# Masking three rows of an attention output on VectorE, with two activation tables and new instruction orders, in a fused transformer kernel on eight cores

## The edit

It does five things. (1) Rows 0 to 2: row_out on ScalarE and mask_row on GpSimd go; mask_out(b) on VectorE reads the bank, multiplies by nz and writes u_sb. (2) load_gelu() stands first on ScalarE and load_exp() directly behind tok_gelu(); the later pair of loads goes, so that two table loads are left where there were five. (3) c_nonzero(0) and (1) move from GpSimd to VectorE. (4) ScalarE's queue issues the text of group 0 ahead of the seven taps. (5) The hand-written orders of all engines change, and the numbers of keep_warm with them; gather_h1() stands ahead of all sends. The core of the diff:

```diff
+            gather_h1()
             send_parts(0, 0)
+            send_parts(0, 2)
             send_parts(0, 1)
-            send_parts(0, 2)
+            send_parts(1, 1)
             send_parts(1, 2)
-            send_parts(1, 1)
             send_parts(1, 0)
-            send_parts(2, 2)
             send_parts(2, 1)
             send_parts(2, 0)
+            send_parts(2, 2)
+            send_parts(3, 0)
+            send_parts(3, 2)
             send_parts(3, 1)
-            send_parts(3, 2)
-            send_parts(3, 0)
-            gather_h1()
             send_out(0)
...
-            def mask_row(b):
-                pool.wait_ge(s_uev, b + 1)
-                pool.wait_ge(s_nz, 1)
-                u = u_sb[b % 2][:].rearrange("p (h t o) -> p h t o", h=NE // 2, o=2)
-                pool.tensor_tensor(u, u, nz[:, ROW_ORDER[b], 0:MAIN].unsqueeze(1).unsqueeze(3).broadcast_to([P, NE // 2, MAIN, 2]),
-                                   ALU.mult).then_inc(s_uc, 1)
-
...
             value_ones()
             rs1(1)
             gather4(0)
+            cast_masks()
             value_blocks(0)
             norm1(1)
+            center_weights()
             value_blocks(1)
-            center_weights()
             rs2(0)
...
+            act.dma_start(text[:, group(0), :], txt[:, group(0), :]).then_inc(s_txt[0], 16)
             act.dma_start(tokw_sb[:, 0:TAPS_A, :], tokw[:, 0:TAPS_A, :]).then_inc(s_w_in[0], 16)
-            act.dma_start(text[:, group(0), :], txt[:, group(0), :]).then_inc(s_txt[0], 16)
...
-            def row_out(b):
-                act.wait_ge(s_av, b + 1)
-                if b > 1:
-                    act.wait_ge(s_tT, b - 1)
-                act.activation(u_sb[b % 2][:], banks[4][:, :], ACT.Copy).then_inc(s_uev, 1)
...
+            load_gelu()
             square1(0)
+            tok_gelu()
+            load_exp()
             widen_gmat()
-            tok_gelu()
             turned(0)
             tok_keys()
+            tok_scaled()
             z_out(0)
+            square1(1)
             v_out(0)
-            square1(1)
-            tok_scaled()
             exps(0)
             tok_queries()
...
+            def mask_out(b):
+
+                dve.wait_ge(s_av, b + 1)
+                dve.wait_ge(s_nz, 1)
+                if b > 1:
+                    dve.wait_ge(s_tT, b - 1)
+                dve.tensor_tensor(u_sb[b % 2][:].rearrange("p (h t o) -> p h t o", h=NE // 2, o=2),
+                                  banks[4][:, :].rearrange("p (h t o) -> p h t o", h=NE // 2, o=2),
+                                  nz[:, ROW_ORDER[b], 0:MAIN].unsqueeze(1).unsqueeze(3).broadcast_to([P, NE // 2, MAIN, 2]),
+                                  ALU.mult).then_inc(s_uc, 1)
...
             c_gates1(0)
             c_gates2(0)
-            mask_tail(1)
+            mask_out(2)
             c_mix(0)
+            c_gates1(1)
             c_var1(0)
-            c_gates1(1)
             c_gates2(1)
             c_mix(1)
             mask_half(0)
             c_var1(1)
             mask_half(1)
+            c_nonzero(0)
             c_hidden(0)
             c_gates1(2)
             c_masked(0)
             c_gates2(2)
+            c_nonzero(1)
             c_mix(2)
             c_hidden(1)
+            c_var2(0)
             c_var1(2)
-            c_var2(0)
             c_masked(1)
             c_norm1(2)
             c_var2(1)
...
+            keep_warm(3, banks[6])
+            tokens_down()
             query_key()
-            keep_warm(5, banks[5])
-            tokens_down()
-            keep_warm(3, banks[6])
+            keep_warm(3, banks[5])
             turn_tokens(0)
-            keep_warm(1, banks[6])
             turn_keys()
+            keep_warm(1, banks[5])
             make_z(0)
             make_v(0)
             scores(0)
-            keep_warm(1, banks[6])
+            tok_queries()
             tok_values()
-            tok_queries()
-            keep_warm(5, banks[6])
+            keep_warm(4, banks[6])
             turn(0)
             turn4(0)
             tok_scores(0)
```

More of the change, by code:

```diff
@@ L140, in at @@
         return self.order.index(f"{name}{g}") + 1
-KP = Names("conv late xT v z")
-KA = Names("gelu xTe xTo xTt ze zo v late")
+KP = Names("conv late xT z v")
+KA = Names("gelu xTe xTo xTt ze zo late v")
 KV = Names("ns xc sq var xn")
@@ L1072, in _ @@
             tok_xn2_turned(0)
-            z_out(1)
+            exps(1)
             sx_out(0)
@@ L1079, in _ @@
             mid(0)
-            load_exp()
             mid(1)
+            probs_turned(1)
+            probs_turned4(1)
+            high(2)
             tok_probs(1)
-            high(2)
+            high(3)
+            mid(2)
             values_out()
-            exps(1)
-            mid(2)
             tok_turned(1)
-            load_gelu()
-            probs_turned4(1)
-            high(3)
-            probs_turned(1)
             max_high(0)
+            square2(1)
             max_mid(0)
@@ L1516, in _ @@
             tok_norm2(0)
+            maxima(1)
+            take_rest(0)
             tok_max(1)
-            take_rest(0)
+            take_rest(1)
             low(0)
-            take_rest(1)
-            maxima(1)
+            attended(1)
+            take_rest(2)
             tok_blocks(1)
-            take_rest(2)
+            center2(1)
             row_max(0, 0)
@@ L1552, in _ @@
             row_max(3, 2)
+            mask_out(1)
+            tok_variance2(1)
             max_rest(3)
+            tok_norm2(1)
+            mask_tail(1)
             max_low(3)
@@ L2001, in _ @@
             tok_weigh(0)
-            keep_warm(4, banks[7])
+            make_z(1)
+            ffn_tables()
+            keep_warm(2, banks[5])
+            scores(1)
             make_v(1)
-            make_z(1)
-            keep_warm(2, banks[7])
+            keep_warm(2, banks[4])
             turn2(0)
             tok_turn2(0)
-            keep_warm(1, banks[7])
             heads_of(0)
             tok_heads(0)
-            keep_warm(2, banks[7])
+            turn4(1)
+            keep_warm(1, banks[3])
             project(0)
+            project(1)
             tok_scores(1)
-            project(1)
-            ffn_tables()
             project(2)
-            scores(1)
+            turn(1)
+            project(3)
+            keep_warm(1, banks[3])
+            weigh(1)
             project_values()
             tok_turn(1)
-            project(3)
+            keep_warm(2, banks[5])
+            pass1(0, 0)
+            pass1(0, 1)
             residual_weights()
-            keep_warm(4, banks[5])
-            pass1(0, 0)
-            turn4(1)
-            pass1(0, 1)
-            turn(1)
+            keep_warm(1, banks[5])
             pass1(0, 2)
+            keep_warm(5, banks[5])
+            turn_max(0)
             tok_weigh(1)
-            weigh(1)
-            turn_max(0)
             keep_warm(2, banks[5])
@@ L2039, in _ @@
             pass2(0, 1)
+            pass2(0, 2)
+            keep_warm(1, banks[5])
             turn_max(1)
[L2041 to L2043 removed]
+            pass2(0, 3)
             tail_turn(0)
             pass1(2, 0)
[L2046 removed]
             pass1(2, 1)
+            weigh_b(0)
             pass1(2, 2)
+            tail_weigh(0)
             pass2(1, 0)
[L2050 to L2051 removed]
             pass2(1, 1)
+            turn_out(0)
             pass2(1, 2)
+            pass1(3, 0)
             turn_max(2)
[L2055 removed]
+            tail_scores(1)
             pass2(1, 3)
[L2057 removed]
+            turn2(1)
             pass1(3, 1)
+            pass1(3, 2)
+            tail_turn(1)
             weigh_b(1)
[L2060 removed]
+            tail_weigh(1)
             pass2(2, 0)
[L2062 removed]
             pass2(2, 1)
+            turn_out(1)
             pass2(2, 2)
[L2065 removed]
+            tok_turn2(1)
             pass2(2, 3)
[L2067 to L2068 removed]
             turn_max(3)
+            turn_out(3)
             weigh_b(2)
[L2071 removed]
             residuals()
             turn_out(2)
[L2074 removed]
             pass2(3, 0)
```

142 lines of the change are left out of this document (57 added, 85 removed).

## The program it belongs to

```
h = gelu(einsum('bnk,kd->bnd', unfold(x), weight) + bias)        # 4 tokens
h = concatenate([h, txt], axis=1)                                # 132 tokens of 64
h = h + attn(layernorm(h), Wq, Wk, Wv)                           # softmax(q k) * scale @ v
h = h + ffn(layernorm(h), ...)
# in ffn, with 4 heads of 16 and 4 experts:
sx = einsum('bsh,ndh->bnsd', x, hl_w) + hl_b ;  pad = sx == 0
att = softmax(q[expert] k * sqrt(d) + causal) ;  qkv = att @ v
qkv = where(pad, 0, qkv)                                         # the mask of the change
gs = softmax(gate(out)) ;  mixed = sum over experts of qkv * gs
hn = layernorm(mixed + resid)
hx = relu(where(fx == 0, 0, fx @ fc1)) ;  hx = where(fx == 0, 0, hx @ fc2)
hx = layernorm(hx + fx) ;  out = hx * softmax(hx @ fgate)
```

## The kernel as it stood

| | us |
|---|---|
| median of 3 runs (lowest to highest) | 94.66 (94.23 to 94.8) |
| the profiled execution | 94.78 |
| its span, core 2 | 92.9 |
| its spans, all cores | 89.8 to 92.9 |
| busy of core 2: TensorE, VectorE, ScalarE, GpSimd | 77.9, 51.0, 45.1, 46.8 |

### Its profile

One profiled execution on the slowest core, in us unless ns is written; L12 is line 12 of the kernel. 1 busy time (PEld: TensorE's weight loads), 2 busy tenths in 40 slices (PEclk: granted clock), 3 DMA queues, 4 the chain that ended last, 5 costly groups with the idle time before them and its releaser, 6 DMA issues.

```text
span 92.9 us, 1760 instructions; the slowest of 8 cores (89.8 to 92.9 us)
## 1 busy us (share of the span) xinstructions
PE 77.9 (84%) x591; PEld 45.3 (49%) x596; DVE 51.0 (55%) x161; ACT 45.1 (49%) x133; POOL 46.8 (50%) x87
## 2 busy tenths in 40 slices
PE   4957689799799999994899998999999998999400
PEld 1345246365455877661543544747685444553200
DVE  4804364028710590486356185163797897846971
ACT  0502639941336457944209975858727740403310
POOL 7500430680640099799702734724044457499760
PEclk9999999999999999998556999999999999999955
DMA  2981950000000143433433440000000000000010
GB/s 39 243 218 38 206 167 0 0 7 0 0 4 0 36 97 92 103 81 71 101 89 73 98 99 24 7 0 0 0 7 0 0 0 0 0 0 7 0 42 16
DMA packets 7034, 4.56 MB, mean 49 GB/s; under 512 B 2220, under 2 KB 6761, under 8 KB 7026
## 3 DMA queue, kind: packets, MB, share of 16 engines
q1 hardware_dynamic: 5842, 3.52, 15.9%
q10 hardware_dynamic: 576, 0.62, 2.4%
q0 software_dynamic: 608, 0.31, 1.4%
HBM read 2.11 MB, written 0.14 MB: 24 GB/s over the span
## 4 chain that ended last, share of the span: by engine, by line
PE 31%; POOL 21%; issue 17%; DVE 13%; ACT 7%; SPq 6%; DMA 3%; POOLq 0%; DVEq 0%
POOL rs L599 6%; SPq L527 4%; PE bank L1593 3%; PE bank L1815 3%; PE bank L1838 3%; PE bank L1844 3%; DMA qstack<-parts 3%; PE bank L1897 2%; POOL kstack L694 2%; SPq L529 2%; POOL rstd L599 2%; PE bank L1867 2%; DVE om L1412 2%; PE bank L1819 2%; PE bank L1767 1%
## 5 line engine op out<-in xcount | busy, mean ns | idle before, releaser
L1593 PE MATMUL bank<-idle 128*128 128x512 bf16 x52 | 17.0, 430 | 1.8 <-DVE idle L1162 1.2
L1307 DVE TENSOR_REDUCE mx<-bank 128x4 f32<-128x512 f32 (+1 forms) x12 | 8.0, 688 | 11.1 <-PE bank L1819 11.0
L694 POOL DMA_DIRECT2D kstack<-parts x16 | 8.4, 532 | 6.2 <-ACT parts L957 6.2
L599 POOL TENSOR_TENSOR rs<-var,half_neg 128x8 f32<-128x8 f32 (+1 forms) x6 | 8.6, 1435 | 4.9 <-DVE var L1424 4.2
L599 POOL TENSOR_TENSOR rstd<-var,half_neg 128x4 f32<-128x4 f32 x4 | 4.1, 1030 | 13.1 <-DVE var L1184 9.5
L993 ACT ACTIVATE pT<-bank 128x512 f32<-128x512 f32 x15 | 8.7, 590 | 1.4 <-PE bank L1844 1.3
L1593 PEld LDWEIGHTS bank<-idle 128*128 128x128 bf16 x57 | 5.0, 107 | 6.8 <-issue 3.1
L1815 PE MATMUL bank<-kstack,qstack 96*128 96x64 bf16 (+1 forms) x64 | 5.4, 224 | 1.7 <-DMA qstack<-parts 1.7
L1844 PE MATMUL bank<-qstack,kstack 99*128 99x512 bf16 (+1 forms) x16 | 6.6, 414 | 0.0
L1838 PE MATMUL bank<-masks_sb 128*128 128x512 bf16 x16 | 6.6, 410 | 0.0
L1815 PEld LDWEIGHTS bank<-kstack,qstack 96*128 96x128 bf16 x64 | 4.1, 107 | 4.9 <-DMA qstack<-parts 2.2
(11 more groups left out here) (267 smaller groups left out, 187.1 us busy)
## 6 DMA issues: line engine op xcount, KB each, us to landing
qstack<-parts SPq DMA_DIRECT2D x24, 66.0 KB, 2.5
k<-in_c SPq DMA_DIRECT2D x1, 456.5 KB, 4.9
masks_f<-in_masks SPq DMA_DIRECT2D x1, 266.0 KB, 3.8
kstack<-parts POOLq DMA_DIRECT2D x16, 16.5 KB, 2.3
text<-in_txt ACTq DMA_DIRECT2D x2, 128.0 KB, 6.4
tokw_sb<-in_tokw ACTq DMA_DIRECT2D x1, 224.0 KB, 3.2
tokw_sb<-in_tokw SPq DMA_DIRECT2D x1, 224.0 KB, 6.3
kA<-in_ca SPq DMA_DIRECT2D x1, 152.0 KB, 6.5
```

The source lines that it names most:

```text
L599: return pool.tensor_tensor(rs, var, half_neg[0:rows, 0:n], ALU.pow)
L694: pool.dma_start(kstack[b][in_stack(i)], parts[b][0:P:2, part, QH:PCOLS]).then_inc(keys_in[b], 16)
L1307: dve.tensor_reduce(dst, banks[k % 2][:, :].rearrange("p (a t) -> p a t", t=keys), axis=AX, op=ALU.max).then_inc(s_p1_free, 1)
L1593: pe.matmul(bank[:, :], idle[:, 0:P], idle[:], start=True, stop=True)
```

## Forecast, written ahead of the run

The slowest core bounds the kernel, through late landings and table loads at the start, SyncE's sends and a half-clock stage. 94.78 + 0.5 (start) - 2.1 (sends) - 0.5 (masks), tail 0, gives 92.7 us; range 90.6 to 95.1.

## On the chip

The kernel now needs 2.9% less time.

| | before | after |
|---|---|---|
| median, us (lowest to highest) | 94.66 (94.23 to 94.8) | 91.92 (91.74 to 92.67) |
| profiled execution | 94.78 | 91.74 |
| its span, slowest core | 92.9 (core 2) | 89.9 (core 7) |

The ratio is 0.9705, 95% interval 0.9632 to 0.9777: faster by 2.8 us. The forecast was 92.7, 0.8 too high; between the two profiled executions the change took 3.0 off where the sum had 2.1. Of the kernel before and its variants 29 of 84 executions took 101 to 105 us, with one to three cores at a mean clock of 0.80 to 0.84, and of the changed kernel and its variants none of 65 took over 100; ratios here leave such disturbed executions out. I go down core 7 of the changed kernel in the order of the prediction's steps. First the list of cores and the page's chain of work that ended last.

The account below looks back on a forecast made before the run.

Parts of the forecast that it names:

- Start: From the first landings to exps(0): later convolve and turn_tokens(0), less the exp load saved, together +0.5 us.
- convolve/turn_tokens +1.4: Start on TensorE: convolve in one slow piece from 7.72, turn_tokens(0) at 13.7 against 12.29; bounds -0.6 and +2.3.
- -0.9 for exps(0): Start on ScalarE: without its table load exps(0) begins when half the maxima are there, 15.5 against 16.45.
- Sends: SyncE's sends up to pass1(2,0): row 2's last transfer lands at 50.3, pass1(2,0) starts then instead of 52.35, -2.1 us.
- half a microsecond for low(1): SyncE's queue at parts(1,2): low(1) ready at 37.9, SyncE there at 37.4, a wait as in the old order.
- TensorE's slack: Ahead of pass1(2,0): TensorE's work ends at 48.9, 1.4 us before the landing at 50.3, if the clock holds.
- Masks: Rows 1 to 3, pass1(2,0) to turn_out(1): VectorE masking removes GpSimd's blocking, 12.05 to 11.6, -0.5 us; bounds 0 and -0.9.
- Tail: Last stage: savings on om and zero comparison against added VectorE work and order, taken as 0; bounds -1.0 and +0.8.
- (a): Start rival: taps land early or TensorE is fast by 7.7, turn_tokens(0) at 11.7, 2.0 better, 90.7 us; chance 0.17.
- (b): Sends rival: the clock falls again near 43, +1.2, with a worse start up to 2.1, 94.4 us; chance 0.24.
- (c): Tail rival: the tail gives its 1.0 us, 91.7 us in all; chance 0.09.
- (d): Sends rival, slower: weigh(1) and add_text(1) make low(1) late and SyncE stands; 3.5 late gives 96.2 us; chance 0.08.

## Review

### Why the prediction was nearly right, and where it was not

**Start: +0.5, was +1.5. This step failed.** The mechanism was as put: taps at 7.12 (forecast 7.7), 0.113 a matmul (0.12), turn_tokens(0) at 14.0 (13.7). The term "convolve/turn_tokens +1.4" measured +1.7. What was missed is what stands behind it: I let the clock rise "during the fillers" and took -0.9 for exps(0) in full, but on the slowest core TensorE was still at half speed at 15.2 (make_z in 1.01, on core 2 of the same run 0.70), so that only 0.25 of the 0.9 was left. On core 1, full speed by then, exps(0) stands 3.25 behind turn_tokens(0), where it was 4.16: the 0.9 is there. And the price of text first against taps first, which the sum hid behind gelu's load, is the 2.4% that the experiment shows. On cores 3 and 6, where the taps came at 5.5 and TensorE had stood for 1.1, the 26 matmuls took 1.61; on five cores where it had stood for 2.5 to 3.3 they took 2.95. The rule of the Trainium skill (TensorE: Matmul & The Clock Gate, What's actually happening), slow by default and released by activity, agrees with this. It doesn't tell the cores apart behind it: core 4 was fast from the first three fillers on, at 10.17, core 7 only from make_v on, at 16.07.

**Sends: -2.1, was -3.6. This step failed too, on the other side.** pass1(2,0) is bound by SyncE's 24th landing, as put, and directly behind it; TensorE's early arrival and the held clock came true. Mis-sized was the queue itself: I took over the old issue times, 17.6 us for 24 sends on core 2. No run changes the order of the sends alone, so what follows is read from rows. The old times hold a wait for low(1), which in the old order is wanted first for row 1 (it ends at 35.15 + 0.93, and SyncE stood for 0.7), and transfers that took longer to issue, 2.2 us in all; with parts(1,1) ahead of parts(1,2) the first is gone, and 24 sends take 15.5 to 17.0 over the cores, where they took 16.7 to 17.6 (2.2 us on core 2 is 17.6 less 24 times 0.64; on core 7 about 1.0 of such time is left). I wrote that SyncE would wait half a microsecond for low(1) "as it did in the old order"; it didn't wait. (The sums in that passage give 37.7 for low(1) and 37.3 for SyncE, not 37.9 and 37.4; both are 1.46 later here, with the first send, and low(1) came about half a microsecond earlier than so forecast.) TensorE's slack was thinner than the 1.4 put down for it: it waited 0.62 for the landing. What makes single issues longer (0.60 or 1.52 for the same transfer) the runs don't tell. My reason "the exp load at 49.19 is gone" holds in the old orders, where the load cost TensorE 0.5 us, but in the new ones the pair put back costs nothing, since there the landing is the last wait. The fillers' part holds, at 0.7 us.

**Masks: -0.5, was -0.55.** 0.69 each for the forecast 0.7, and the blocked 16 columns gone. Alone in the old orders the masks give about 0.5 over the cores (11.6 to 11.8 for 12.05 to 12.47). In the changed kernel the mean over the cores is 0.3, and which part of it is theirs is not shown apart from the other new orders.

**Tail: 0, was -0.3**, inside its bounds. The masks alone give 0.2 of it. The zero comparison takes 0.28 on VectorE (forecast 0.35), c_gates1(1) ahead of c_var1(0) costs nothing.

**Rivals.** (a) was there on cores 3 and 6 (1.61 for the 26 matmuls, spans 85.4 and 85.9), and as put the slowest core counts. (b) did not come in this kernel. (c) no. (d) did not come, but its cover was as thin as put: low(1) was ready at about 38.65 and SyncE came to it at 38.6.

The two misses nearly cancel (+1.0 and -1.5), the tail adds -0.3, and the total came out 0.8 too high. That is luck as much as method: the figure for a queue was read off as a duration, waits included.

### What to carry to other kernels

Of two transfers that the start waited for, that of the work which keeps TensorE busy had to go first, even though the other one opens the longer chain. What nobody wants early can go behind both: here it brought the landings forward, though a gain in time isn't shown. When an order changes, count the instructions of a queue and their bare durations and place the waits anew; a stretch read off the old trace carries its old stalls along. A wait for GpSimd in TensorE's order cost its length (1.97 us) and then the clock behind it.
